# A scan layer and a mixture of experts on one core: dummy matmuls in the prologue, and another order of VectorE's, ScalarE's and GpSimd's work

## The chip, the core and the metric

One core of one Trainium2 chip. The metric is the device time of one execution in microseconds (us); before the change it is 429.55, the median of three runs (429.28 to 429.67).

## What is computed

The input `x` has 16 batches of 128 tokens with 256 channels. Two residual steps follow each other; cut to what matters:

```
def wkv(decay, first, k, v):            # per batch and channel, over 128 tokens
    # y_t = sum over the past of exp(k) v, decayed, over the same sum of exp(k)
def ffn(x):                             # 2048 tokens, 256 channels
    probs = softmax(x @ gate.T)         # 32 experts, top 8, those under 0.05 dropped, renormalised
    for e in range(32):
        g, u = split(x @ w_gu[e].T)     # 2 * 96
        out += (silu(g) * u) @ w_d[e].T * combine[:, e]
x = x + tanh(g_xattn) * wkv(decay, first, layernorm(x), ctx)
x = x + tanh(g_ffn) * ffn(layernorm(x))
```

## The kernel before

**Tiles.** The batches come in 8 pairs (256 tokens) for the scan and in 4 groups (512 tokens) for the experts; pairs 0 and 1 are group 0. The 32 experts with 96 inner channels are cut into 24 blocks (`NJ`) of 4 inner channels of every expert, so that a block fills 128 rows. Unit `n` is block `n % 24` for group `n // 24`; there are 96. Products are made from fp16 halves (high x high, low x high, high x low), so a projection of a unit (`gate_up`, L771) has 2 x 6 matmuls and its `down` (L796) 6.

**A pair's way.** Statistics of `x` (VectorE for pairs 0 and 1, L479; ScalarE for the others, L270 to L277), the scale on GpSimd (`pool_scale1`, L417 to L419), the norm on ScalarE (`act_norm1`, L292), transposed on TensorE (`pe_keys`, L722), the exponential on ScalarE (`act_exp`, L302, which needs a table load before it and another before the next SiLU). Then VectorE: values (L502), scan (L511), sums (L516), two reciprocals (L522), mix (L526), residual (L531, into `xT`). For the second norm: transposes (`pe_natural`, L734), statistics (`stats2`), scale (`pool_scale2`), norm (`act_norm2`, L311), transposes (`pe_normalised`, L742), the high half on ScalarE (`act_x_high`, L317) and the low half on VectorE (`dve_x_low`, L535). Projections of a group start when the low half is there.

**A unit's way.** Projection on TensorE, SiLU on ScalarE (L334), `dve_prod` (L582), `dve_h` (times the routing weight, L589), high half on ScalarE (`act_high`, L341), low half on VectorE (`dve_low`, L436), `down`. A ring of two PSUM buffers holds gates, of three the other halves. After the last unit of a group VectorE evacuates the accumulator (L598), which the next group's first `down` waits for.

**Weights.** Each block is loaded into a ring of four stages (SyncE), its high half is made by ScalarE (L263; for blocks that GpSimd finishes a second activation, L265), its low half by VectorE (`dve_weight_low`, L574) or, for the blocks in `POOL_LOWS`, by GpSimd (L431). The stage is free after the low half.

**Order.** Every engine has its instructions in one order, written out by hand, and semaphores between them. First comes a prologue, in which units 0 to 7 (`OPEN`) are projected for pair 0 alone (half 0). Then a loop over steps `m` from -8 to 95: steps -8 to -1 project units 0 to 7 for pair 1, step 0 and 1 have no projection, step `m` from 2 on projects unit `m + 6` and does `down(m)`. In step `m` VectorE does `dve_prod` of the step's projection, `dve_low(m + 1)`, a weight block, a piece of some pair's work and `dve_h(m + 3)`. `pair_at(m, two, even, odd)` says whether a pair's piece is due in step `m`: `two` is the offset for pair 2, and the base of pairs 2 and 3 is -6. So with an offset of 8 for odd pairs, the key transposes and the exponential of pair 3 are due in step 2; they stand ahead of that step's other work on TensorE and ScalarE. `routed_at` does the same for routing (logits on TensorE, L752; `dve_route_logits` from L543, the exponential L321, `dve_route_weights`, `dve_route_spread`, transposes L762, `act_comb` L327). GpSimd waits for `sums_ready`, counted up at each reciprocal, ahead of its weight blocks.

In the prologue TensorE begins with the key transposes of pairs 0 and 1, then waits for the residual of pair 0.

Of the kernel before, what the change touches and what calls it, by code (L numbers as in the profile page):

```python
# [11 lines left out]
P = 128  # L12
# [18 lines left out]
POOL_LOWS = (0, 1, 2, 3, 11, 12, 18, 19)  # L31
# [32 lines left out]
def rwkv_moe_kernel(nc, x, xt, ctx, params, gate_wt, weights, out):  # L64
    with ExitStack() as st:
# [111 lines left out]

        def routed_at(m, off):
            at = m - off + LEAD
            return at // NJ if at % NJ == 0 and 0 < at // NJ < NG else None  # L180
# [13 lines left out]
        def projected_at(m):  # L194
# [3 lines left out]
            return (m + LEAD, None) if OPEN <= m + LEAD < NU else None  # L198

# [144 lines left out]
        def _(act):  # L344
# [21 lines left out]
            act_stats1(act, ch, 3)  # L366
            act_norm1(act, 2)
            act_norm1(act, 3)
# [3 lines left out]
            weight_high(act, 4)  # L372
            weight_high(act, 5)
            act_silu(act, 0, 0)
            weight_high(act, 6)
            act_silu(act, 1, 0)
            weight_high(act, 7)
            act_silu(act, 2, 0)
            act_silu(act, 3, 0)
            act_norm2(act, 1)  # L380
            act_silu(act, 4, 0)
            act_x_high(act, 1)
            act_silu(act, 5, 0)
            act_silu(act, 6, 0)
            act_silu(act, 7, 0)
            act_route_exp(act, 0)
            for m in range(-OPEN, NU):
# [4 lines left out]
                if m == -3:  # L392
                    act_comb(act, 0)
                if (g := routed_at(m, 3)) is not None:
                    act_comb(act, g)
                if (unit := projected_at(m)) is not None:
                    act_silu(act, *unit)
                if 0 <= m + 1 < NU:
                    act_high(act, m + 1)
                if (p := pair_at(m, 15, 13, 21)) is not None:  # L400
                    act_norm2(act, p)
                if (p := pair_at(m, 16, 14, 22)) is not None:
                    act_x_high(act, p)
                if (p := pair_at(m, 12, 10, None)) is not None:
                    act_stats2(act, ch, p)
                if (p := pair_at(m, None, -7, -5)) is not None and p > 3:
                    act_stats1(act, ch, p)
                if (p := pair_at(m, None, -1, 0)) is not None and p > 3:
                    act_norm1(act, p)
                if OPEN <= m + 10 < NJ:  # L410
# [29 lines left out]
        def _(pool):  # L440
# [17 lines left out]
            pool_scale1(pool, ch, 3)  # L458
# [3 lines left out]
            pool_weight_low(pool, 3)  # L462
            pool_scale2(pool, ch, 1)
            for m in range(-OPEN, NU):
                if (p := pair_at(m, None, -7, -5)) is not None and p > 3:
                    pool_scale1(pool, ch, p)
                if (p := pair_at(m, 8, None, 15)) is not None and p < 4:
                    pool.wait_ge(sums_ready, KH * p + 2)
                    pool_weight_low(pool, 11 if p == 2 else 18)
                if (p := pair_at(m, 9, None, 16)) is not None and p < 4:  # L470
                    pool.wait_ge(sums_ready, KH * p + 3)
                    pool_weight_low(pool, 12 if p == 2 else 19)
                if (p := pair_at(m, 12, 10, 19)) is not None:
# [45 lines left out]
        def dve_inverse(dve, ch, kh, batches=slice(0, PAIR)):  # L519
            den = G[:, kh, batches, 0:T]  # L520
# [80 lines left out]
        def _(dve):  # L601
# [31 lines left out]
            dve_values(dve, ch, 1, 0)  # L633
            dve_scan(dve, ch, 1, 0)
            dve_stats2(dve, ch, 0)
            dve_values(dve, ch, 1, 1)
            dve_scan(dve, ch, 1, 1)
            dve_sums(dve, ch, 1, 0)
# [238 lines left out]
```

## Time and profile before

| | |
|---|---|
| median of three runs | 429.55 us (429.28 to 429.67) |
| the profiled execution | 429.59 us, its span 427.8 us |
| TensorE busy | 395.3 us, 92% of the span |
| VectorE busy | 314.0 us, 73% |
| ScalarE busy | 206.8 us, 48% |
| GpSimd busy | 36.5 us, 9% |
| chain that ended last | TensorE 77%, VectorE 16%, rest under 3% each |
| HBM | 42 GB/s over the span |

Busy times are shares of the whole span; a step of the work can have another bound than the whole. In timelines each row has its start and the duration of one instruction, or of a run of like ones (x count), and in brackets how long the engine had been idle before and for whom it waited. Matmuls overlap their successors, so their pace is read from start to start.

### The profile page before, as it was taken

The page shows a single profiled execution, that of the slowest core. Times are in us where ns is not written, and L with a number is a line of the kernel's source. Part 1 is how long each engine was busy: PE and PEld are TensorE (multiplying, and loading weights), DVE is VectorE, ACT ScalarE, POOL GpSimd, SP SyncE. Part 2 cuts the span into 40 slices and gives each one's busy share as a digit, 9 for nine tenths or more (in the row PEclk, how much of TensorE's full clock was granted, in tenths as well). Part 3 has the DMA queues.
Part 4 walks back from the last instruction along what each step waited for, and adds up shares of the span by engine and source line. Part 5 has one row for each costly group of instructions (what it writes and reads, how often), then busy time and mean ns, then how long its engine had stood idle before and what let it go on. Part 6 is the DMA issues. An engine that isn't in the chain of part 4 may idle for free.

```text
span 427.8 us, 5642 instructions
## 1 busy us (share of the span) xinstructions
PE 395.3 (92%) x2032; PEld 195.2 (46%) x2032; DVE 314.0 (73%) x566; ACT 206.8 (48%) x403; POOL 36.5 (9%) x60
## 2 busy tenths in 40 slices
PE   2159988899999999999999999999999999999996
PEld 1038843344454444444445444444444444444442
DVE  5999799999866897679656898679647555544555
ACT  5974586567558334445458334442244332233232
POOL 3550003213200000101100000100100000000000
PEclk9999999999999999999999999999999999999999
DMA  7824531336000010000000010000000010000001
GB/s 243 276 71 133 168 98 66 98 116 214 3 2 0 2 49 0 2 0 1 2 1 2 0 51 0 1 2 1 2 0 2 0 49 2 1 2 0 0 2 49
DMA packets 11452, 18.23 MB, mean 43 GB/s; under 512 B 1184, under 2 KB 7328, under 8 KB 11424
## 3 DMA queue, kind: packets, MB, share of 16 engines
q1 hardware_dynamic: 11136, 17.83, 12.8%
q8 instruction: 16, 0.26, 0.3%
q14 instruction: 12, 0.10, 0.1%
q10 hardware_dynamic: 288, 0.04, 0.1%
HBM read 15.77 MB, written 2.10 MB: 42 GB/s over the span
## 4 chain that ended last, share of the span: by engine, by line
PE 77%; DVE 16%; issue 2%; ACT 2%; DMA 1%; POOL 1%; DVEq 0%; POOLq 0%
PE ps_gate L771 25%; PE ps_up L771 25%; PE ps_acc L796 24%; DVE h_lo L436 3%; DVE G L522 2%; DVE hidden L582 2%; DVE w_lo L574 2%; DVE G L516 2%; DVE G L511 2%; DVE hidden L589 1%; DMA x_nat<-in_x 1%; PE ps_h L734 1%; DVE G L526 1%; PE ps_h L742 1%; PE ps_h L752 1%
## 5 line engine op out<-in xcount | busy, mean ns | idle before, releaser
L334 ACT ACTIVATE hidden<-ps_gate 128x512 f32<-128x512 f32 (+1 forms) x104 | 58.5, 564 | 190.3 <-PE ps_gate L771 190.1
L582 DVE TENSOR_TENSOR hidden<-hidden,ps_up 128x512 f32<-128x512 f32 (+1 forms) x104 | 66.8, 645 | 97.1 <-PE ps_up L771 85.7
L771 PE MATMUL ps_gate<-xn_hi,w_hi 128*128 128x512 f16 (+1 forms) x208 | 75.9, 365 | 2.2 <-DVE xn_lo L535 1.6
L796 PE MATMUL ps_acc<-h_hi,w_hi 128*128 128x512 f16 x192 | 72.8, 379 | 4.4 <-DVE h_lo L436 3.4
L771 PE MATMUL ps_gate<-xn_hi,w_lo 128*128 128x512 f16 (+1 forms) x208 | 76.0, 365 | 0.0
L771 PE MATMUL ps_gate<-xn_lo,w_hi 128*128 128x512 f16 (+1 forms) x208 | 76.0, 365 | 0.0
L771 PE MATMUL ps_up<-xn_hi,w_hi 128*128 128x512 f16 (+1 forms) x208 | 75.9, 365 | 0.0
L771 PE MATMUL ps_up<-xn_lo,w_hi 128*128 128x512 f16 (+1 forms) x208 | 75.9, 365 | 0.0
L771 PE MATMUL ps_up<-xn_hi,w_lo 128*128 128x512 f16 (+1 forms) x208 | 75.8, 365 | 0.0
L796 PE MATMUL ps_acc<-h_hi,w_lo 128*128 128x512 f16 x192 | 72.8, 379 | 0.0
L796 PE MATMUL ps_acc<-h_lo,w_hi 128*128 128x512 f16 x192 | 72.8, 379 | 0.0
L436 DVE TENSOR_TENSOR h_lo<-hidden,h_hi 128x512 f16<-128x512 f32 x96 | 68.9, 718 | 0.8 <-ACT h_hi L341 0.7
L589 DVE TENSOR_TENSOR hidden<-hidden,comb 128x512 f32<-128x512 f32 x96 | 66.0, 687 | 1.2
L341 ACT CAST h_hi<-hidden 128x512 f16<-128x512 f32 x96 | 58.5, 610 | 4.9 <-DVE hidden L589 4.9
L796 PEld LDWEIGHTS ps_acc<-h_hi,w_hi 128*128 128x128 f16 x192 | 18.8, 98 | 29.9 <-DVE h_lo L436 6.1
L771 PEld LDWEIGHTS ps_gate<-xn_hi,w_lo 128*128 128x128 f16 x208 | 20.5, 99 | 21.4
L771 PEld LDWEIGHTS ps_up<-xn_hi,w_hi 128*128 128x128 f16 x208 | 20.5, 99 | 21.3
L771 PEld LDWEIGHTS ps_up<-xn_lo,w_hi 128*128 128x128 f16 x208 | 20.5, 99 | 21.3
L771 PEld LDWEIGHTS ps_up<-xn_hi,w_lo 128*128 128x128 f16 x208 | 20.5, 99 | 21.3
L771 PEld LDWEIGHTS ps_gate<-xn_hi,w_hi 128*128 128x128 f16 x208 | 20.5, 98 | 21.3 <-POOL w_lo L431 1.9
L796 PEld LDWEIGHTS ps_acc<-h_hi,w_lo 128*128 128x128 f16 x192 | 18.8, 98 | 22.7
L771 PEld LDWEIGHTS ps_gate<-xn_lo,w_hi 128*128 128x128 f16 x208 | 20.5, 99 | 18.8
(112 smaller groups left out, 352.5 us busy)
## 6 DMA issues: line engine op xcount, KB each, us to landing
w_stage<-in_weights SPq DMA_DIRECT2D x24, 384.0 KB, 3.0
x_nat<-in_x SPq DMA_DIRECT2D x8, 256.0 KB, 5.4
ctxT<-in_ctx SPq DMA_DIRECT2D x8, 256.0 KB, 5.7
xT<-in_xt SPq DMA_DIRECT2D x8, 256.0 KB, 6.1
out_y<-xT SPq DMA_DIRECT2D x8, 256.0 KB, 2.1
gate_w<-in_gate ACTq DMA_DIRECT2D x1, 32.0 KB, 2.8
par<-in_params ACTq DMA_DIRECT2D x1, 4.0 KB, 2.4
```

Of the source, the lines that this page charges most:

```text
L334: nc.scalar.activation(hidden[:, n % HRING, columns(half)], ps_gate[:, e % 2, 0:width(half)], ACT.Silu, scale=GU_UNSCALE).then_inc(silu_re ...
L341: nc.scalar.copy(h_hi[:, n % SRING, :], hidden[:, n % HRING, :]).then_inc(hh_ready, 1)
L436: nc.vector.tensor_tensor(h_lo[:, n % SRING, :], hidden[:, n % HRING, :], h_hi[:, n % SRING, :], ALU.subtract).then_inc(hl_ready, 1)
L511: ch.link(nc.vector.tensor_tensor_scan(flat(G[:, kh]), flat(lam[:, kh]), flat(F[:, p % 2, kh]), 0.0, ALU.mult, ALU.add))
L516: ch.link(nc.vector.scalar_tensor_tensor(now, now, c_in[:, kh:kh + 1], F[:, p % 2, kh, :, 1:], ALU.mult, ALU.add))
L522: ch.link(nc.vector.reciprocal(den, den))
L526: ch.link(nc.vector.scalar_tensor_tensor(num, num, tg[:, 0:1], G[:, kh, 0:PAIR, 0:T], ALU.mult, ALU.mult))
L574: nc.vector.scalar_tensor_tensor(w_lo[:, j, :], w_stage[:, j % WRING, :], WSCALE, w_hi[:, j, :], ALU.mult, ALU.subtract).then_inc(wl_dve, 1)
L582: nc.vector.tensor_tensor(h, h, ps_up[:, e % 3, 0:width(half)], ALU.mult).then_inc(prod_ready, 1)
L589: nc.vector.tensor_tensor(h, h, comb[:, n // NJ % 2, :], ALU.mult).then_inc(h_ready, 1)
L771: last = nc.tensor.matmul(acc, w[:, j, col], xx[:, kh, tok], start=(kh == 0 and i == 0), stop=(kh == KH - 1 and i == 2))
L796: last = nc.tensor.matmul(ps_acc[:, m, :], w[:, j, col], h[:, n % SRING, :], start=(j == 0 and i == 0), stop=(j == NJ - 1 and i == 2), ski ...
```

## The change

TensorE gets dummy matmuls of 256 columns in the prologue, of the identity matrix read as fp16, into a PSUM buffer that nothing else uses then: 28 before the first transposes, 48 behind those of pair 1, 16 behind a new wait for `sums_ready` 2 (the second reciprocal of pair 0), 20 and 8 around the key transposes of pair 2. The second norm's statistics of pair 0 go ahead of pair 1's scan on VectorE. Pair 3's first norm (statistics, scale, norm) goes from the prologue to steps 0 and 1 (`first_norm_at`). Low half 4 goes from VectorE to GpSimd (so block 4 gets its second activation); low halves 5 to 7, products 0 to 5, the low half of pair 1 and its transposes change places, and the logits come after unit 7. In the loop, `h` and the halves of units 0 to 2 are made in steps -4 to 0 (`cast_at`), high halves 8 and 9 in steps -6 and -5, low halves from 13 on one step later (`low_at`), pair 2's first scan goes to the prologue and its second to step -5 (from 0), pair 2's second norm one step later, and the evacuation to the end of a group's last step's units in place of the start of the next step. Pair 1's first reciprocal is one instruction, so `sums_ready` counts one less. Leading blanks are cut here.

```diff
 
-POOL_LOWS = (0, 1, 2, 3, 11, 12, 18, 19)
+POOL_LOWS = (0, 1, 2, 3, 4, 11, 12, 18, 19)
...
+def first_norm_at(m, three, even, odd):
+    if m == three:
+        return 3
+    p = pair_at(m, None, even, odd)
+    return p if p is not None and p > 3 else None
+
+
...
+
+
+def cast_at(m):
+    if m < 2:
+        return {-3: 0, -2: 1, -1: 2}.get(m)
+    return m + 1 if m + 1 < NU else None
+
+
+def low_at(m):
+    for j in range(OPEN, NJ):
+        if j not in POOL_LOWS and m == (j - 9 if j < 11 else j - 8):
+            return j
+    return None
...
-    act_stats1(act, ch, 3)
+    weight_high(act, 4)
     act_norm1(act, 2)
-    act_norm1(act, 3)
     act_norm2(act, 0)
     act_exp(act, 2)
     act_x_high(act, 0)
-    weight_high(act, 4)
     weight_high(act, 5)
-    act_silu(act, 0, 0)
+    for n in range(4):
+        act_silu(act, n, 0)
     weight_high(act, 6)
-    act_silu(act, 1, 0)
+    act_silu(act, 4, 0)
     weight_high(act, 7)
-    act_silu(act, 2, 0)
-    act_silu(act, 3, 0)
+    act_silu(act, 5, 0)
     act_norm2(act, 1)
-    act_silu(act, 4, 0)
+    act_silu(act, 6, 0)
     act_x_high(act, 1)
-    act_silu(act, 5, 0)
-    act_silu(act, 6, 0)
     act_silu(act, 7, 0)
     act_route_exp(act, 0)
     for m in range(-OPEN, NU):
...
             act_exp(act, p)
         if m == -3:
             act_comb(act, 0)
+        if m in (-6, -5):
+            weight_high(act, OPEN + 6 + m)
         if (g := routed_at(m, 3)) is not None:
             act_comb(act, g)
         if (unit := projected_at(m)) is not None:
             act_silu(act, *unit)
-        if 0 <= m + 1 < NU:
-            act_high(act, m + 1)
-        if (p := pair_at(m, 15, 13, 21)) is not None:
+        if (n := cast_at(m)) is not None:
+            act_high(act, n)
+        if (p := pair_at(m, 16, 13, 21)) is not None:
             act_norm2(act, p)
-        if (p := pair_at(m, 16, 14, 22)) is not None:
+        if (p := pair_at(m, 17, 14, 22)) is not None:
             act_x_high(act, p)
-        if (p := pair_at(m, 12, 10, None)) is not None:
+        if (p := pair_at(m, 13, 10, None)) is not None:
             act_stats2(act, ch, p)
-        if (p := pair_at(m, None, -7, -5)) is not None and p > 3:
+        if (p := first_norm_at(m, 0, -7, -5)) is not None:
             act_stats1(act, ch, p)
-        if (p := pair_at(m, None, -1, 0)) is not None and p > 3:
+        if (p := first_norm_at(m, 1, -1, 0)) is not None:
             act_norm1(act, p)
-        if OPEN <= m + 10 < NJ:
+        if OPEN + 2 <= m + 10 < NJ:
             weight_high(act, m + 10)
...
     pool_weight_low(pool, 0)
     pool_weight_low(pool, 1)
     pool_scale1(pool, ch, 2)
-    pool_scale1(pool, ch, 3)
     pool_scale2(pool, ch, 0)
     pool.wait_ge(sums_ready, 3)
     pool_weight_low(pool, 2)
     pool_weight_low(pool, 3)
+    pool_weight_low(pool, 4)
     pool_scale2(pool, ch, 1)
     for m in range(-OPEN, NU):
-        if (p := pair_at(m, None, -7, -5)) is not None and p > 3:
+        if (p := first_norm_at(m, 0, -7, -5)) is not None:
             pool_scale1(pool, ch, p)
         if (p := pair_at(m, 8, None, 15)) is not None and p < 4:
-            pool.wait_ge(sums_ready, KH * p + 2)
+            pool.wait_ge(sums_ready, KH * p + 1)
             pool_weight_low(pool, 11 if p == 2 else 18)
         if (p := pair_at(m, 9, None, 16)) is not None and p < 4:
-            pool.wait_ge(sums_ready, KH * p + 3)
+            pool.wait_ge(sums_ready, KH * p + 2)
             pool_weight_low(pool, 12 if p == 2 else 19)
-        if (p := pair_at(m, 12, 10, 19)) is not None:
+        if (p := pair_at(m, 13, 10, 19)) is not None:
...
-def dve_inverse(dve, ch, kh, batches=slice(0, PAIR)):
-    den = G[:, kh, batches, 0:T]
+def dve_inverse(dve, ch, kh):
+    den = G[:, kh, 0:PAIR, 0:T]
...
+    dve_stats2(dve, ch, 0)
     dve_scan(dve, ch, 1, 0)
-    dve_stats2(dve, ch, 0)
     dve_values(dve, ch, 1, 1)
     dve_scan(dve, ch, 1, 1)
     dve_sums(dve, ch, 1, 0)
+    dve_x_low(dve, 0)
     dve_sums(dve, ch, 1, 1)
-    dve_inverse(dve, ch, 0, slice(0, 1))
-    dve_x_low(dve, 0)
-    dve_inverse(dve, ch, 0, slice(1, PAIR))
+    dve_inverse(dve, ch, 0)
+    dve_prod(dve, 0, 0)
     dve_inverse(dve, ch, 1)
+    dve_prod(dve, 1, 0)
+    dve_prod(dve, 2, 0)
     dve_mix(dve, ch, 0)
     dve_mix(dve, ch, 1)
     dve_residual(dve, 1)
-    dve_prod(dve, 0, 0)
-    dve_weight_low(dve, 4)
-    dve_stats2(dve, ch, 1)
-    dve_prod(dve, 1, 0)
-    dve_prod(dve, 2, 0)
     dve_prod(dve, 3, 0)
     dve_weight_low(dve, 5)
+    dve_stats2(dve, ch, 1)
     dve_prod(dve, 4, 0)
+    dve_prod(dve, 5, 0)
     dve_weight_low(dve, 6)
+    dve_weight_low(dve, 7)
     dve_x_low(dve, 1)
-    dve_weight_low(dve, 7)
-    dve_prod(dve, 5, 0)
     dve_prod(dve, 6, 0)
     dve_route_logits(dve, ch, 0)
     dve_values(dve, ch, 2, 0)
     dve_values(dve, ch, 2, 1)
     dve_prod(dve, 7, 0)
+    dve_scan(dve, ch, 2, 0)
     dve_route_weights(dve, ch, 0)
     for m in range(-OPEN, NU):
-        if m > 0 and m % NJ == 0:
-            dve_evacuate(dve, m // NJ - 1)
         if (g := routed_at(m, 0)) is not None:
             dve_route_logits(dve, ch, g)
-        if (p := pair_at(m, 17, 15, 23)) is not None:
+        if (p := pair_at(m, 18, 15, 23)) is not None:
             dve_x_low(dve, p)
-        if m == -1:
-            dve_low(dve, 0)
         if (unit := projected_at(m)) is not None:
             dve_prod(dve, *unit)
-        if m == -1:
-            dve_low(dve, 1)
-        if 2 <= m + 1 < NU:
+        if m in (-4, -3):
+            dve_h(dve, m + 4)
+        if m in (-3, -2):
+            dve_low(dve, m + 3)
+        if 3 <= m + 1 < NU:
             dve_low(dve, m + 1)
+        if m >= 0 and m % NJ == NJ - 1 and m + 1 < NU:
+            dve_evacuate(dve, m // NJ)
         if (g := routed_at(m, 0)) is not None:
             dve_route_weights(dve, ch, g)
         if m == 1 - OPEN:
             dve_route_spread(dve, ch, 0)
         if (g := routed_at(m, 1)) is not None:
             dve_route_spread(dve, ch, g)
-        if OPEN <= m + 9 < NJ and m + 9 not in POOL_LOWS:
-            dve_weight_low(dve, m + 9)
+        if (j := low_at(m)) is not None:
+            dve_weight_low(dve, j)
+        if m == 0:
+            dve_low(dve, 2)
         if (p := pair_at(m, None, 2, 9)) is not None:
             dve_values(dve, ch, p, 0)
             dve_values(dve, ch, p, 1)
-        if (p := pair_at(m, 1, 3, 11)) is not None:
+        if (p := pair_at(m, None, 3, 11)) is not None:
             dve_scan(dve, ch, p, 0)
-        if (p := pair_at(m, 6, 4, 12)) is not None:
+        if (p := pair_at(m, 1, 4, 12)) is not None:
...
-        if 0 <= m + 3 < NU:
+        if 2 <= m + 3 < NU:
...
+def pe_warm(pe, count):
+
+    spare = ident[:].bitcast(F16)
+    for _ in range(count):
+        nc.tensor.matmul(ps_gate[:, 1, 0:2 * P], spare[:, 0:P], spare, start=True, stop=True)
+
 @block.tensor
 def _(pe):
     pe.wait_ge(ident_ready, 1)
+    pe_warm(pe, 28)
     pe_keys(pe, 0)
     pe_keys(pe, 1)
+    pe_warm(pe, 48)
+    pe.wait_ge(sums_ready, 2)
+    pe_warm(pe, 16)
     pe_natural(pe, 0)
+    pe_warm(pe, 20)
     pe_keys(pe, 2)
+    pe_warm(pe, 8)
     pe_normalised(pe, 0)
     for n in range(OPEN):
         gate_up(pe, n, 0)
-        if n == 1:
+        if n == 4:
             pe_natural(pe, 1)
-        if n == 4:
+        if n == 6:
             pe_normalised(pe, 1)
-        if n == 6:
-            pe.wait_ge(gate_split, 1)
-            pe_logits(pe, 0)
-            pe_logits(pe, 1)
+    pe.wait_ge(gate_split, 1)
+    pe_logits(pe, 0)
+    pe_logits(pe, 1)
     for m in range(-OPEN, NU):
         if (g := routed_at(m, 0)) is not None:
             pe_logits(pe, PAIR * g)
...
-        if (p := pair_at(m, 12, 10, 19)) is not None:
+        if (p := pair_at(m, 13, 10, 19)) is not None:
             pe_natural(pe, p)
-        if (p := pair_at(m, 16, 14, 22)) is not None:
+        if (p := pair_at(m, 17, 14, 22)) is not None:
```

## Rows read from the trace of the kernel before

**Rows 1.** TensorE's waits over the whole span: total, times, longest.
```profile
PE ps_acc L796 <- DVE h_lo L436: 3.4, 5, 1.6
...
PE ps_h L734 <- DVE xT L531: 1.4, 2, 1.0
PE ps_acc L796 <- DVE xT L598: 1.0, 2, 0.5
```

**Rows 2.** The chain of waits: start, us, what (count).
```profile
29.85 1.28 PE ps_up L771 x6
...
34.45 0.66 PE ps_up L771 x6
...
107.17 1.29 PE ps_gate L771 x6
```

**Rows 3.** VectorE in three stretches: us, busy (instructions), granted clock, DMA.
```profile
26.30:41.40 15.10, 13.71 (x25) 1.00 0.39 114
41.40:58.00 16.60, 13.51 (x42) 1.00 0.40 136
64.40:107.60 43.20, 42.60 (x56) 1.00 0.38 121
```

**Rows 4.** Timeline, all engines, first pair's norm: start, us, engine, line [idle before].
```profile
20.14 1.11 PE L734 MATMUL ps_up<-ident,xT 128*128 128x128 f32 x4 [10.16 <-DVE xT L531]
...
21.72 0.76 DVE L479 BATCH_NORM_STATS2 st<-ps_up 128x6 f32<-128x256 f32 x2
...
24.66 1.02 ACT L311 ACTIVATE xn<-ps_up,nm,rs 128x256 f32<-128x256 f32 x2 [0.51 <-POOL nm L419]
...
26.88 0.59 ACT L317 CAST xn_hi<-ps_up 128x512 f16<-128x512 f32 x1 [0.47 <-PE ps_up L742]
...
28.41 0.37 PE L771 MATMUL ps_gate<-xn_hi,w_hi 128*128 128x256 f16 x1 [1.56 <-DVE xn_lo L535]
```

**Rows 5.** Timeline of VectorE, around the steps named.
```profile
33.04 0.95 DVE L574 SCALAR_TENSOR_TENSOR w_lo<-w_stage,w_hi 128x768 f16<-128x768 f32 x1
...
39.04 0.68 DVE L535 TENSOR_TENSOR xn_lo<-ps_h,xn_hi 128x512 f16<-128x512 f32 x1
...
41.41 0.29 DVE L543 TENSOR_REDUCE top<-ps_h 128x4 f32<-128x128 f32 x1
...
57.41 0.68 DVE L589 TENSOR_TENSOR hidden<-hidden,comb 128x512 f32<-128x512 f32 x1
...
64.39 0.68 DVE L582 TENSOR_TENSOR hidden<-hidden,ps_up 128x512 f32<-128x512 f32 x1
64.99 2.14 DVE L436 TENSOR_TENSOR h_lo<-hidden,h_hi 128x512 f16<-128x512 f32 x1
...
98.22 1.54 DVE L436 TENSOR_TENSOR h_lo<-hidden,h_hi 128x512 f16<-128x512 f32 x1
```

**Rows 6.** Timeline of ScalarE: table load to SiLU, statistics to next.
```profile
60.24 1.28 ACT L302 ACT_TABLE_LOAD   x1
...
63.69 0.60 ACT L334 ACTIVATE hidden<-ps_gate 128x512 f32<-128x512 f32 x1
...
100.76 0.42 ACT L270 ACTIVATE unread<-x_nat 128x256 f16<-128x256 f32 x1
...
103.15 0.84 ACT L263 ACTIVATE w_hi<-w_stage 128x768 f16<-128x768 f32 x1
```

**Rows 7.** Timeline of GpSimd: a `w_lo`, and a scale's first and last.
```profile
64.94 1.64 POOL L431 TENSOR_TENSOR w_lo<-w_stage,w_hi 128x768 f16<-128x768 f32 x1 [28.67 <-DVEq L521]
...
111.91 0.19 POOL L417 TENSOR_SCALAR ve<-dev 128x2 f32<-128x2 f32 x1 [7.03 <-ACTq L277]
...
112.96 0.20 POOL L419 TENSOR_TENSOR nm<-less,rs 128x2 f32<-128x2 f32 x1
```

**Rows 8.** Timeline of TensorE: key transposes of pair three, down 11.
```profile
58.03 0.60 PE L722 MATMUL ps_h<-ident,xn 128*128 128x128 f32 x4
...
100.85 0.38 PE L796 MATMUL ps_acc<-h_hi,w_hi 128*128 128x512 f16 x1
```

## The prediction

> **What bounds the kernel now.** Times are microseconds of the profiled execution, 429.59 as a whole (span 427.8, 1.8 around it); the median of the three runs is 429.55, so the sum needs no correction. A measurement of this kernel can tell about 0.2%, 0.86 us, from no change. I read the chain of waits first. From 107.17 on it is TensorE almost alone, groups of six 512-column matmuls at 1.29 each [rows 2]. So the end moves by what TensorE gains or loses before 107, plus its few later waits. TensorE's list of waits gives those: 3.4 on VectorE's `h_lo`, 1.4 on the residual before a transpose, 1.0 (two of 0.5) on VectorE's evacuation at two group boundaries [rows 1]. Between 64.4 and 107.6 VectorE is busy 42.60 of 43.20 [rows 3]: it sets the pace there and TensorE runs just behind. Before that it is not full: 13.71 of 15.10 and 13.51 of 16.60 [rows 3].
>
> **Dummy matmuls.** The granted clock reads 1.00 everywhere, but the matmuls tell two levels: six with 256 columns take 1.28 in the first projections and 0.66 three microseconds later [rows 2], 1.2 and then 2.4 GHz. The change keeps TensorE busy, so I take projections and transposes at the fast level from the start. That is some 21 matmuls at 0.11, 2.2 us. I book **nothing** for it: as the next parts show, TensorE then waits for weights and norms made by others. What counts is that four transposes take 0.60 [rows 8] in place of 1.11 [rows 4]. The dummies themselves (120 of 256 columns) cost nothing as long as each group ends inside a wait. The 16 behind the second reciprocal's signal (about 16.5) need 1.8 or 3.5 and the natural transposes start at 20.14; the 20 and the 8 behind fit into the waits ahead of 22.8 and 24 only at the fast level.
>
> **First pair's norm earlier.** Transposes end 0.5 earlier at 20.75, and the statistics stand ahead of the scan: they start at 20.8, not 21.72 [rows 4], so 0.9 earlier. ScalarE's norm goes from 24.66 to 23.74. Between it and the first projection lie 3.75 (24.66 to 28.41), of which 0.47 was ScalarE waiting for transposes [rows 4]; now these end under the exponentials. First projection: 23.74 + 3.28 = 27.0, 1.4 earlier. The two weight activations of block 4 now stand ahead of this, in the place of pair three's statistics, which took longer.
>
> **What eats that.** GpSimd makes `w_lo` 2, 3, 4 at 1.64 each [rows 7] once the sums of pair one are done, about 27.5: block 4 is ready at 32.4. VectorE does two reciprocals and three products until 32.05, and the mix behind them has two SBUF inputs. The row for this: `h_lo`, else 0.68, took 2.14 beside GpSimd's `w_lo` [rows 5, 7]. So mix starts at 32.4, 0.35 late. Mix 1.04, residual 0.61, product 0.33 (start to start, like the reciprocals' 1.78, as the same work ran in VectorE's timeline before), `w_lo` 5 at 0.95 [rows 5]: unit 5 starts at 35.4. Statistics (1.3), two products, `w_lo` 6: unit 6 runs from 38.25 to 39.6, with the transposes of pair one's norm behind it, two units later in the order than before. They end at 40.2, the cast at 40.85, and `xn_lo` of pair one, which VectorE has reached at 39.0, starts at 40.9 against 39.04 [rows 5]. VectorE idles 1.9. Product 6 and the logits' matmuls follow: routing starts at 42.4 against 41.41 [rows 5]. I reach the same from the windows: 26.1 + 13.71 + 0.8 (sums) - 0.95 (`w_lo` 4, now GpSimd's) + 0.35 + 1.9 + 0.7 (logits) = 42.6. The earlier start is gone.
>
> On SBUF: the Trainium skill, "SBUF — State Buffer", section Who interferes with whom, says that a VectorE instruction with two SBUF inputs and a GpSimd one that reads SBUF exclude each other for the whole instruction; by it mix waits for all of what is left of block 4, as in the row, and without it the sum would be 0.35 lower.
>
> **Second half projections.** Pair two's first scan moves into the wait for the exponential and `h` and `h_lo` 0 and 1 move ahead, so the idle 3.1 us of VectorE (16.60 - 13.51) are filled. The second scan (1.25) is in too. `h`(2) ends at 42.4 + 13.5 + 1.25 = 57.15; before it ran from 57.41 to 58.1 with that scan still ahead [rows 5]. VectorE is 2.2 ahead. Down 0 no longer waits for `h_lo`; downs 0 and 1 run from 54.6 to 57.2.
>
> **Pair three's norm, the step that decides.** It leaves the prologue and goes to steps 0 (ScalarE statistics, GpSimd scale) and 1 (norm), while its key transposes on TensorE stay ahead of everything in step 2. In step -1 ScalarE now also casts `h`(2), so the statistics can't start before 57.7. They take 2.4 (100.76 to 103.15 [rows 6]), GpSimd's three operations 1.25 (111.91 to 113.16 [rows 7]), the norm 1.1 (as for the first pair, 1.02 [rows 4]): key transposes at 62.6, against 58.03 with no wait [rows 8]. TensorE stands 5.4 us behind down 1. ScalarE then splits block 11 (1.5), loads a table, exponentiates, loads back (60.24 to 63.69, 3.45 [rows 6]): SiLU of unit 8 at 67.5. VectorE meanwhile waits 1.8 for `w_hi` 10, which stands behind the statistics, then 4 us for that SiLU, with `h_lo`(3) and all of pair two's reciprocals queued behind. Its product 8 starts at 68.15, against 64.39 [rows 5]: **3.75 late**.
>
> **What is recovered.** From there VectorE has the same work as before and no idle time to give. Its slack to TensorE is what it can lose unseen: least where no moved `w_lo` helps, at down 11, where `h_lo` ended at 99.76 and TensorE asked at 100.85 [rows 5, 8], 1.1. TensorE gets back the wait of 0.4 before the transposes of pair three (1.4 less 1.0 [rows 1]). So it leaves the stage 3.75 - 1.1 - 0.4 = 2.25 late. The evacuation, moved ahead of the other work of a group's last step, ends two microseconds before TensorE needs the accumulator: minus 1.0 as recorded, 1.3 with the restart; I take 1.15. Sum: 429.6 + 2.25 - 1.15 = **430.7**.
>
> Bounds. Each of GpSimd's scales (1.25 [rows 7]) may be held up by, or slip ahead of, one VectorE instruction; that is 0.5 either way at each of the two places where it counts. GpSimd's blocks 11, 12, 18, 19 may meet other instructions now: `h_lo` took 1.54 beside one [rows 5], so 0.9 either way for each of two. With the other sums, 429.3 to 432.2.
>
> **Rivals.** *The norm of pair three is hidden, faster.* If `h`(2) comes early enough, or TensorE reaches step 2 late enough, that the norm is there when its transposes are due, and unit 8 isn't held up, VectorE reaches product 8 at 57.15 + 5.1 (two `w_lo`, sums, two `h`, an `h_lo`) = 62.2, 2.2 before now. That shows at the end: 429.6 - 2.2 - 1.15 = 426.3. For it: ScalarE is busy only half of the time (48% of the span). Against it: it works in order, and what stands ahead of the statistics waits for VectorE. It decides if the keys' wait is under 2 us. Values in between come from a half-hidden chain: some 428.5 to 430.4, no change.
>
> *The clock falls in that wait, slower.* A wait of 1.6 [rows 1] left the 2.4 GHz intact, one of 10.16 was followed by slow transposes [rows 4]; 5.4 lies between. Then units 8 and 9 start at half speed, at most the 2.2 of the prologue: 432.9; since VectorE is then the later one, more likely 0.3: 431.0. The Trainium skill, "TensorE: Matmul & The Clock Gate", section HAM oscillation, has the clock fall back in idle gaps of such kind; by it this case would be the one to expect, with that same time.
>
> *The dummies run at 1.2 GHz, slower.* Then 48 and 16 of them last beyond 20.14, the 20 and 8 delay key and norm transposes, and the first projection comes at some 31 in place of 27: about 435. Against it: 28 run without a gap from 1.5 on, and the projections were at the fast level 4.4 us after the first of them.
>
> *The dummies do nothing.* If the clock stays low in the prologue without delaying anything, the first units take 0.65 more each; TensorE waits for `w_lo` 4 to 6 there anyway: 430.7 to 431.2, inside the forecast.
>
> **Chances.** Forecast 0.48 (a quarter of it below 430.4), norm hidden 0.24, half-hidden 0.10, clock falls 0.14, dummies slow 0.04. Faster by over 0.2% (below 428.7): 0.25 with the edge of the half-hidden. Within: 0.22. Slower (above 430.4): 0.53. Range 427.7 to 432.7: it leaves out the best of the hidden case and the slow dummies. The forecast's own range is 429.3 to 432.2.
>
> **What would show it.** First projection near 27.0 with six 256-column matmuls at 0.66; units 5 and 6 preceded by waits for VectorE's `w_lo`; `xn_lo` of pair one about 40.9; VectorE without gaps from routing to `h`(2); a wait of about 5 us of TensorE on the key transposes of pair three (L722) for ScalarE's `xn`; VectorE waiting some 4 us for SiLU 8; no wait on L598. No wait before those transposes, or one under 2 us, would prove the forecast wrong; so would product 8 before 64.

## The result, and the profile after

| | before | after |
|---|---|---|
| median | 429.55 us | 435.06 us (434.63 to 435.92, 4 runs) |
| ratio | | 1.0132 (95%: 1.0117 to 1.0147) |
| the profiled execution | 429.59 us | 435.92 us, its span 434.1 us |

The change costs 5.5 us. The direction was forecast, the size was not: 435.06 lies above the range. The profiled execution is 0.9 above the median, which matters below, since executions of this version differ from each other.

TensorE's waits (engine, line, released by: total, times, longest), the lines that answer to [rows 1]:

```profile
PE ps_h L741 <- ACT xn L312: 5.9, 1, 5.9
PE ps_up L761 <- ACT xn L331: 1.9, 1, 1.9
PE ps_gate L790 <- DVE w_lo L592: 1.8, 2, 1.5
...
PE ps_gate L790 <- DVE xn_lo L553: 1.6, 1, 1.6
...
PE ps_up L790 <- DVE hidden L600: 0.9, 1, 0.9
...
PE ps_acc L815 <- DVE h_lo L454: 0.2, 1, 0.2
```

3.4 of waits for `h_lo` have shrunk to 0.2, the two waits for the evacuation are gone, and one of 5.9 has come: the key transposes of pair three wait for the norm. Little `h_lo` in this list means, here, that TensorE itself is late.

The stretches (us, then busy time with instructions of TensorE, its weight loads, VectorE, ScalarE, GpSimd; granted clock; DMA share; GB/s):

```profile
24.00:26.00 2.00, 0.18 (x2) 0.00 (x0) 1.72 (x2) 1.01 (x3) 0.96 (x1) 1.00 0.00 0
26.00:28.00 2.00, 0.66 (x4) 0.42 (x4) 0.56 (x1) 1.99 (x5) 0.00 (x0) 0.76 0.02 4
28.00:32.00 4.00, 3.72 (x18) 2.71 (x19) 3.28 (x5) 1.75 (x3) 3.07 (x2) 0.50 0.09 28
32.00:36.00 4.00, 4.00 (x30) 3.23 (x29) 2.67 (x4) 0.98 (x3) 1.76 (x2) 0.76 0.78 234
60.00:64.00 4.00, 0.69 (x4) 0.10 (x1) 2.67 (x4) 3.19 (x11) 0.37 (x2) 1.00 0.54 190
64.00:68.00 4.00, 1.40 (x6) 1.06 (x7) 3.07 (x4) 2.92 (x5) 1.34 (x2) 0.58 0.29 105
68.00:72.00 4.00, 4.00 (x12) 1.48 (x11) 0.00 (x0) 3.94 (x7) 0.00 (x0) 0.57 0.00 0
72.00:76.00 4.00, 4.00 (x20) 1.84 (x19) 3.69 (x3) 3.23 (x7) 1.65 (x1) 1.00 0.15 41
```

The granted clock falls twice to the 1.2 GHz level: at the first projections (0.50 from 28 to 32) and behind the wait for pair three's norm (0.58 and 0.57). "Busy" hides it: TensorE is 4.00 of 4.00 busy from 68 to 72 and does 12 matmuls, where it does 20 from 72 to 76.

Timeline, first pair's norm (start, duration, engine, line, idle before), answering to [rows 4]:

```profile
20.79 0.76 DVE L497 BATCH_NORM_STATS2 st<-ps_up 128x6 f32<-128x256 f32 x2 [0.48 <-PE ps_up L753]
...
22.18 1.55 POOL L436 TENSOR_TENSOR rs<-ve,halfpow 128x2 f32<-128x2 f32 x1 [1.82 <-DVE ve L513]
23.81 1.15 POOL L437 TENSOR_TENSOR nm<-less,rs 128x2 f32<-128x2 f32 x1
24.99 1.02 ACT L331 ACTIVATE xn<-ps_up,nm,rs 128x256 f32<-128x256 f32 x2 [3.31 <-POOL nm L437]
...
28.28 0.37 PE L790 MATMUL ps_gate<-xn_hi,w_hi 128*128 128x256 f16 x1 [1.56 <-DVE xn_lo L553]
...
44.03 0.69 DVE L553 TENSOR_TENSOR xn_lo<-ps_h,xn_hi 128x512 f16<-128x512 f32 x1 [1.76 <-ACT xn_hi L337]
...
45.66 0.29 DVE L561 TENSOR_REDUCE top<-ps_h 128x4 f32<-128x128 f32 x1 [0.61 <-PE ps_h L771]
```

The statistics do start 0.93 earlier than in [rows 4], at the time forecast (20.8). But the norm comes at 24.99, 0.33 later than there: GpSimd's two tiny operations on 256 numbers take 1.55 and 1.15. Routing starts at 45.66, 4.25 later than in [rows 5].

Timeline, pair three's norm and unit 8, answering to [rows 5, 6, 8]:

```profile
59.91 0.68 DVE L607 TENSOR_TENSOR hidden<-hidden,comb 128x512 f32<-128x512 f32 x1
...
61.15 0.41 ACT L290 ACTIVATE unread<-x_nat 128x256 f16<-128x256 f32 x1
...
65.45 1.09 ACT L312 ACTIVATE xn<-x_nat,nm,rs 128x256 f32<-128x256 f32 x2 [1.08 <-POOL nm L437]
66.60 1.12 PE L741 MATMUL ps_h<-ident,xn 128*128 128x128 f32 x4 [5.91 <-ACT xn L312]
67.51 0.63 PE L790 MATMUL ps_gate<-xn_hi,w_hi 128*128 128x512 f16 x1
...
72.04 0.38 PE L815 MATMUL ps_acc<-h_hi,w_hi 128*128 128x512 f16 x1
72.31 0.69 DVE L600 TENSOR_TENSOR hidden<-hidden,ps_up 128x512 f32<-128x512 f32 x1 [4.77 <-PE ps_up L790]
...
75.93 0.38 PE L815 MATMUL ps_acc<-h_hi,w_hi 128*128 128x512 f16 x1
```

The order is the one forecast: `h`(2), statistics, scale, norm, transposes. Then unit 8 takes 4.53 (67.51 to 72.04) where two groups of six take 2.58 at full speed; its first nine matmuls are 0.63 long with starts 0.43 apart, against 0.22 at the full clock. Product 8 starts at 72.31, 7.9 later than in [rows 5]. Down 3 starts at 75.93; before it started at 67.19, so TensorE is 8.7 late there. At down 13 it is 7.6 late (117.24 against 109.60), and 7.6 less 1.3 for the evacuation are the 6.3 of the span.

### The profile page after: what moved, and what is told of

Same layout as the page of the kernel before. It is cut to its first block, busy times and chain, and to the rows that moved or that the text cites. A ratio compares the mean times of both kernels' runs of the same rounds, so it can differ in the third digit from the quotient of the medians.

```text
span 434.1 us, 5879 instructions
## 1 busy us (share of the span) xinstructions
PE 411.4 (95%) x2152; PEld 207.9 (48%) x2152; DVE 312.6 (72%) x564; ACT 207.2 (48%) x404; POOL 40.2 (9%) x61
## 4 chain that ended last, share of the span: by engine, by line
PE 87%; DVE 6%; ACT 2%; issue 1%; POOL 1%; DMA 1%; DVEq 0%; ACTq 0%; POOLq 0%
PE ps_gate L790 28%; PE ps_up L790 28%; PE ps_acc L815 28%; DVE G L540 1%; DVE hidden L600 1%; POOL rs L436 1%; PE ps_h L761 1%; DMA x_nat<-in_x 1%; PE ps_h L741 1%; PE ps_h L753 1%; DVE w_lo L592 1%; PE ps_h L771 1%; DVE G L529 1%; POOL nm L437 1%; DVE st L497 1%
```

## The experiments

All times are medians, with the ratio to the kernel before on the same chip.

**Pair three's norm early.** Only the place of this norm is changed in the kernel after: statistics and scale (the first pair of lines) and the norm.

```
-  first_norm_at(m, 0, -7, -5)
+  first_norm_at(m, -5, -7, -5)
-  first_norm_at(m, 1, -1, 0)
+  first_norm_at(m, -3, -1, 0)
```

> The changed kernel, but pair 3's first norm (statistics and scale in step -5, norm in step -3) instead of steps 0 and 1. If that norm is the main loss: no wait of TensorE before the key transposes of pair 3 (5.9 us in the changed kernel), no fall of the clock there, down 3 near 70 instead of 75.9, the whole near 429 to 430. If the loss comes from elsewhere (first projection late, order of the low halves), the wait goes but the time stays at 433 or more.

429.44 (428.27 to 430.52, 10 runs), 0.9998 [0.9987, 1.001]. The 5.9 wait is gone and 5.6 us with it; down 3 starts at 67.44. The late norm is the cause of the loss; the whole rest of the change, with the norm at this place, comes to no difference.

**The clock held through that wait.** Dummies behind down 1, started by SiLU 7 of the second half.

```
+  if m == 1:
+      pe.wait_ge(silu_ready, 2 * OPEN)
+      pe_warm(pe, 50)
```

> The changed kernel with 50 more dummy matmuls behind down 1, inside the 5.9 us wait for pair 3's norm; they add output-neutral work only. If the fall of the clock there costs what the rows show (unit 8 in 4.5 instead of 2.6 us, transposes 0.9 instead of 0.45), the whole comes to about 432.8, 2.3 less than the changed kernel's 435.06. If VectorE or ScalarE hold the next step anyway (SiLU 8 behind table loads), it stays within 0.7 of 435.

432.98, 1.0075 [1.006, 1.0091]: 2.1 less than the kernel after. Unit 8 takes 2.59 in its profile, at a granted clock of 1.00:

```profile
64.00:68.00 4.00, 3.55 (x23) 2.04 (x21) 2.23 (x4) 3.77 (x5) 0.18 (x1) 1.00 0.33 98
```

Not all of the 2.1 is the clock behind the wait. The profiled executions differ by 2.9, and 1.2 of that is there at routing, ahead of this edit: in this execution the matmuls are at full pace again from 31.4 on, in that of the kernel after from 33.9 on.

```profile
44.43 0.29 DVE L561 TENSOR_REDUCE top<-ps_h 128x4 f32<-128x128 f32 x1 [0.61 <-PE ps_h L771]
...
70.87 0.69 DVE L600 TENSOR_TENSOR hidden<-hidden,ps_up 128x512 f32<-128x512 f32 x1 [4.57 <-ACT hidden L354]
...
114.35 0.38 PE L815 MATMUL ps_acc<-h_hi,w_hi 128*128 128x512 f16 x1
```

From routing to product 8 it is 26.44 for 26.65, and from there to down 13 (114.35) 43.48 for 44.93. So the clock behind the wait costs 1.7: 0.2 up to product 8, 1.45 behind it.

**No dummies at all** (every `pe_warm` call out, and the `wait_ge(sums_ready, 2)` among them).

> The changed kernel without any dummy matmul and without the wait for the second reciprocal's signal. If the dummies are worth nothing, since the clock was at half speed again when the first projections came, the time stays within 0.5 of 435.06. If they help by faster transposes, it is 0.5 to 1 more; if they delay transposes, as much less.

435.97 (435.39 to 436.61), 1.0149 [1.0135, 1.0163]: 0.9 slower than with them in the median, but runs and intervals overlap, so that this is not clear of noise. In the profile the first projection comes at 29.09 and not 28.28: the transposes on its way run at half speed (1.11 for four, with 0.66).

**The evacuation's move alone**, in the kernel before.

```
-  if m > 0 and m % NJ == 0:
-      dve_evacuate(dve, m // NJ - 1)
...
+  if m >= 0 and m % NJ == NJ - 1 and m + 1 < NU:
+      dve_evacuate(dve, m // NJ)
```

> The kernel before with one part of the change: VectorE's evacuation moved from the start of a group's first step to behind the low half in the last step of the group before. If the waits of 0.5 at two boundaries are all of it, 429.55 falls by 1.0 to 1.3, to 428.3 to 428.5. If VectorE's wait for the half-done signal delays other work there, no gain.

428.23, 0.9968 [0.9955, 0.998]: 1.3 gained, and no wait on the evacuation in the profile.

**Statistics behind the scan again**, on top of the first experiment.

```
-  dve_stats2(dve, ch, 0)
   dve_scan(dve, ch, 1, 0)
+  dve_stats2(dve, ch, 0)
```

> The kernel of the run with pair 3's norm early, with one part undone: the statistics of pair 0's second norm again behind pair 1's first scan. If their early place is worth nothing because GpSimd's scale is then blocked by two scans of VectorE (2.77 us for it in the changed kernel, 1.5 before), ScalarE's norm of pair 0 starts within 0.4 of where it does now and the whole stays within 0.6 of 429.4. If the early place is worth what it moved (0.9 us), the norm starts 0.9 later and the whole is near 430.3.

428.33 (427.83 to 428.96), 0.9972 [0.996, 0.9983]: 1.1 faster. Undoing a part that was to start the first projections earlier starts them earlier (27.66, with 28.13 in the first experiment). Of the 1.1, only 0.4 to 0.5 is there between executions whose mean granted clock over the whole span is equal (427.83 to 428.06 against 428.27 and 428.49 at 0.999 or 1.00, 428.6 to 428.96 against 429.08 to 429.44 at 0.996); the rest is that four of the first experiment's ten were at 0.992, and none of these. This is called the fifth kernel below. GpSimd's rows in it, and the scan beside them:

```profile
22.83 0.80 POOL L436 TENSOR_TENSOR rs<-ve,halfpow 128x2 f32<-128x2 f32 x1 [2.65 <-DVE ve L513]
...
23.11 1.23 DVE L529 TENSOR_TENSOR_SCAN G<-lam,F 128x516 f32<-128x516 f32 x1
...
23.71 0.62 POOL L437 TENSOR_TENSOR nm<-less,rs 128x2 f32<-128x2 f32 x1
```

In the kernel after:

```profile
22.02 1.23 DVE L529 TENSOR_TENSOR_SCAN G<-lam,F 128x516 f32<-128x516 f32 x1
22.18 1.55 POOL L436 TENSOR_TENSOR rs<-ve,halfpow 128x2 f32<-128x2 f32 x1 [1.82 <-DVE ve L513]
...
23.73 1.23 DVE L529 TENSOR_TENSOR_SCAN G<-lam,F 128x516 f32<-128x516 f32 x1
23.81 1.15 POOL L437 TENSOR_TENSOR nm<-less,rs 128x2 f32<-128x2 f32 x1
...
119.82 0.69 POOL L436 TENSOR_TENSOR rs<-ve,halfpow 128x2 f32<-128x2 f32 x1
120.59 0.20 POOL L437 TENSOR_TENSOR nm<-less,rs 128x2 f32<-128x2 f32 x1
```

The last two rows show the durations without a scan: 0.69 and 0.20. An operation that starts inside a scan does not end before it: `rs` at 22.18 ends 0.48 behind the scan's end (23.25), and both `nm` end with their scan's (24.96, and 24.33 in the fifth kernel). `rs` at 22.83, which starts 0.28 ahead of a scan, takes 0.80 and ends inside it. So both orders meet scans; the new one lets `rs` start just behind the start of one.

**The new loop with the old prologue.** The kernel before, with scan (2, 0) at the prologue's end and every change inside the loops; the norm of pair three stays in the prologue.

> The prologue of the kernel before (its order, pair 3's norm in it, no dummies, low half 4 on VectorE) with the loop of the changed kernel (h and halves 0 to 2 early, pair 2's scans earlier, low halves from 13 one step later, evacuation earlier). If the loss lies in the prologue and in pair 3's norm and the new loop is a gain, VectorE starts the loop about 2.5 us further on and the whole is 425.0 to 427.0. If the new loop gives only the evacuation's 1.3, it is 428.2.

425.32 (425.14 to 425.44), 0.9899 [0.9885, 0.9914]. The loop's order with this scan is worth 4.2, 1.3 of it the evacuation. The loss is all in the prologue's order and in the norm that left it.

**That with dummies in the prologue's waits:** 28 and 48 around the key transposes, 28 behind the second reciprocal's signal, then 18, 18 and 14 ahead of each next group of transposes and the first projection.

> The kernel of the run before this one with dummy matmuls in all waits of the prologue, also between the norm's transposes and the first projection, so that the clock is at 2.4 GHz there. If nothing waits for the first projections (VectorE and GpSimd hold them back), it is the same within 0.5; if TensorE's 2.2 us of slow projections count, up to 2 less.

425.0 (424.84 to 425.06), 0.9891 [0.9875, 0.9908]: the fastest kernel of this study, 4.6 below the one before. The projections run at full speed from 28.07, and that brings only 0.3, since VectorE's work sets their pace.

**The late norm alone** in the new loop (pair three's statistics and norm out of the prologue, to steps 0 and 1).

> The kernel with the old prologue and the new loop, with pair 3's first norm alone moved to steps 0 and 1 as in the change. If that part is the main loss in itself, it costs 5 to 8 us here, with a wait of about 5 us before the key transposes of pair 3. If it only hurt together with the late prologue, under 2.

431.4 (430.43 to 432.39, 6 runs), 1.0041 [1.0027, 1.0054]: 6.1 slower than the loop without it. The same wait comes (a line of its list of waits, and two of its stretches):

```profile
PE ps_h L744 <- ACT xn L312: 5.4, 1, 5.4
```

```profile
60.00:64.00 4.00, 1.81 (x7) 1.20 (x8) 3.07 (x4) 2.93 (x5) 0.94 (x2) 0.51 0.32 99
64.00:68.00 4.00, 4.00 (x14) 1.50 (x12) 0.16 (x1) 3.96 (x6) 0.00 (x0) 0.64 0.00 0
```

So the wait does not hang on the rest of the change.

**The norm at steps -5 and -3** in the fastest kernel, as in the first experiment.

> The kernel with the old prologue, the new loop and the dummies in all waits (425.0), with pair 3's first norm out of the prologue, to steps -5 and -3 where ScalarE waits for TensorE. If only the place in steps 0 and 1 was the trouble, it stays within 0.5 of 425.0, with no wait before pair 3's key transposes. If taking 2.4 us of statistics out of the prologue is worth something by itself, up to 1 less.

426.09, 0.9914: 1.1 slower than in the prologue, which was not expected. TensorE then waits 1.7 for `h_lo` at down 3, where it waited 0.8. The profile shows why that place costs more: the norm's statistics and the norm itself stand ahead of SiLUs on ScalarE, VectorE waits 0.20 and 0.41 for two of these where it waited for none, and product 8 comes at 63.77 instead of 62.86.

**Sums first** (`dve_sums(dve, ch, 1, 1)` ahead of `dve_x_low(dve, 0)`, on the fifth kernel).

> The kernel with pair 3's norm early and the statistics behind the scan (428.33), with one more part undone: the second sums of pair 1 again ahead of the low half of pair 0. In the changed order VectorE stands idle for 1.7 us before that low half with those sums queued behind it, and GpSimd's low halves 2 to 4 start behind them. If that idle time is what the order of the prologue costs first, the first reciprocal and GpSimd start 0.8 earlier and the whole is 427.4 to 427.8. If low halves 5 and 6 are held up by something else, it stays at 428.3.

428.96, but twelve runs lie in three clusters: 427.4 to 427.6, 428.7 to 429.0, 430.0 to 430.2. Their mean granted clocks are 0.999 to 1.00, 0.996 and 0.992. Inconclusive as a time of the kernel: where the clock stayed, it is 0.5 below the fifth kernel (427.35 to 427.56 against 427.83 to 428.06), at 0.996 it is not below it. Its profile shows the fall:

```profile
28.00:30.00 2.00, 2.00 (x14) 1.58 (x14) 1.43 (x1) 1.40 (x2) 2.00 (x2) 0.70 0.16 20
30.00:32.00 2.00, 2.00 (x12) 1.40 (x10) 1.63 (x2) 0.38 (x1) 2.00 (x2) 0.50 0.73 233
```

The clock fell in the midst of the projections in this execution, though not in that of the fifth kernel.

**`w_lo` 4 on GpSimd** in the fastest kernel (4 into `POOL_LOWS`, its `dve_weight_low` out).

> The kernel with the old prologue, the new loop and the dummies in all waits (425.0), with low half 4 made by GpSimd as in the change. If giving it away relieves VectorE (0.87 us) and GpSimd is early enough there, the whole is 424.2 to 424.8. If GpSimd's three low halves in a row come too late for unit 4 or block VectorE's mix, it is 425.0 or more.

425.1, 0.9891: no difference.

**Dummies up to the first projection** in the kernel after: 28 for 16, 20 for 8, 14 new ones behind the norm's transposes.

> The changed kernel with more dummies in the prologue: 28 for 16 after the second reciprocal's signal, 20 for 8 ahead of the norm's transposes, 14 new ones between these and the first projection. If the clock falls in the waits of 1.9 and 1.6 us ahead of the first projection and VectorE, whose products stand between the reciprocals, waits for the slow projections, the time falls by 1.5 to 2.5, to 432.5 to 433.5, and its scatter to under 0.6. If the slow projections cost nothing, it stays at 435.1.

434.16 (432.98 to 434.39), 1.0095 [1.0081, 1.0108]: 0.9 faster, where 1.5 to 2.5 was expected, and a spread of 1.4 instead of under 0.6, with a mean clock of 0.991 or 0.992 in all five: this spread is not the clock's. In its profile the clock is 1.00 up to 36:

```profile
28.00:32.00 4.00, 3.97 (x38) 3.44 (x36) 3.82 (x5) 2.40 (x4) 3.17 (x2) 1.00 0.12 31
32.00:36.00 4.00, 3.75 (x31) 2.60 (x28) 3.90 (x8) 1.65 (x4) 1.67 (x2) 1.00 0.74 245
```

and VectorE reaches

```profile
43.60 0.29 DVE L561 TENSOR_REDUCE top<-ps_h 128x4 f32<-128x128 f32 x1 [0.61 <-PE ps_h L771]
```

With the same work and the first projection only 0.1 earlier (28.18), routing starts 2.06 earlier than at 45.66. From first projection to routing it takes 15.4, where it took 17.4. These 2.0 are what the half clock cost between the two profiled executions; the first is the slowest of its kernel and the second the fastest of its own, so the medians show less of it. The wait of 5.9 and the low clock behind it are still there.

**The clock held in the fifth kernel and in the sums-first kernel**, by the same dummies.

> The kernel of e5 (the change with pair 3's norm early and the statistics behind the scan) with the dummies up to the first projection. If e5's scatter (427.83 to 428.96) is the clock's, this one lies at 427.8 to 428.2 with a scatter under 0.6; if not, it scatters as before.

> The kernel of e10 (e5 with the second sums of pair 1 ahead of pair 0's low half again) with the same dummies up to the first projection. If e10's scatter (427.35 to 430.23) is the clock's, this one lies at 427.0 to 427.6 with a scatter under 0.6. If VectorE's idle time with the sums queued behind it counts, it is 0.5 to 0.9 under e13.

428.59 and 428.16: against 428.33 no gain, against 428.96 0.8. Both are above what was expected (427.8 to 428.2 and 427.0 to 427.6). The spread falls from 2.9 to 1.0 in the second and stays at 0.9 in the first, for 1.1; under 0.6 was expected. What is left comes with a load (a row of the second, the sums-first kernel):

```profile
21.37 0.84 ACT L283 ACTIVATE w_hi<-w_stage 128x768 f16<-128x768 f32 x1 [3.12 <-DMA w_stage<-in_weights]
```

In the kernel after ScalarE waits 0.70 at this place. So the same load, behind the same ones in its queue, is there up to 2.3 later, and the new order puts pair two's norm behind it.

**Block 4's high half back behind the first cast** (on the sums-first kernel with the clock held).

> The kernel of e14, with ScalarE's high half of block 4 again behind pair 0's high half instead of ahead of pair 2's first norm. If the landing of block 4's load, which differs from execution to execution, delays pair 2's norm, its key transposes and, through the dummies and the exponential, pair 0's norm, the scatter falls under 0.5 and the time to 426.8 to 427.6. If the scatter is something else, it stays at 427.5 to 428.5.

428.85 (428.77 to 429.12, 11 runs), 0.9983. The spread is down to 0.35, so the load was its source, but the time is 0.7 worse, where up to 1.6 better was expected: these activations now stand ahead of SiLU 0, for which VectorE waits 1.9.

**Residual of pair one ahead of products 0 to 2** (on that).

> The kernel of e15, with both reciprocals, mix and residual of pair 1 again ahead of the products of units 0 to 2. If the late residual (34.65 against 31.76 in e7) makes pair 1's second norm and the routing late, this gains 1 to 2 over e15 and comes to 425.3 to 426.3. If the place of the low halves 5 to 7 and of unit 6 hold the norm back anyway, it gains under 0.3.

428.38, 0.9967: 0.5 better, where 1 to 2 were expected. The residual is 2.0 earlier (32.95 for 34.99), routing only 0.3 (43.74 for 44.08), as the statistics behind it still wait for transposes after unit 4.

**Pair one's norm at its old place in every engine's order** (on that; transposes behind units 1 and 4).

> The kernel of e16, with pair 1's second norm again as in the kernel before: its transposes behind units 1 and 4 (not 4 and 6) on TensorE, its statistics behind product 0 and its low half ahead of low half 7 on VectorE, ScalarE's norm and cast to match. If this order is what is left of the loss, VectorE's wait of 1.8 us for the cast goes, routing starts near 41.5 to 42.0 instead of 43.7, and the whole comes to 426.0 to 426.8. If GpSimd's late low halves 2 to 4 are the rest, it stays over 427.5.

429.39 (427.84 to 430.94, 12 runs), 0.999 [0.9975, 1.0005]: 426.0 to 426.8 was expected, and it is in clusters again (427.8 to 428.0, 429.3 to 429.7, 430.9). TensorE reaches the transposes long before the residual:

```profile
33.73 1.12 PE L755 MATMUL ps_h<-ident,xT 128*128 128x128 f32 x4 [2.94 <-DVE xT L551]
34.63 0.42 PE L792 MATMUL ps_gate<-xn_hi,w_hi 128*128 128x256 f16 x1
34.85 0.42 PE L792 MATMUL ps_gate<-xn_lo,w_hi 128*128 128x256 f16 x1
```

It waits 2.9, and the next unit runs at half speed. A part put back by itself brings its own wait.

## Why the prediction was too low

The wait that was to decide came nearly as forecast. What failed are two terms. TensorE's clock was booked at nothing twice, at the first projections and behind that wait, and cost 2.0 and 1.7 in the profiled executions. GpSimd's scale of the first pair was carried over at 1.5 and took 2.8.

**The evacuation and the loop's order: right.** No wait on the evacuation is left; alone it gives 1.3, where 1.15 was booked. With the norm in place the loop's order gives 4.2 in all.

**Dummy matmuls: the clock's level missed.** Forecast was the fast level from the start. The transposes on the way do run fast, but TensorE then waits 1.9 and 1.6, and six 256-column matmuls take 1.28 again. Booking nothing for it was near the truth in the old order (0.3). In the new one it was not, as VectorE there does products ahead of pair one's mix:

```profile
31.14 0.42 DVE L600 TENSOR_TENSOR hidden<-hidden,ps_up 128x256 f32<-128x256 f32 x1 [0.44 <-PE ps_up L790]
...
33.70 0.42 DVE L600 TENSOR_TENSOR hidden<-hidden,ps_up 128x256 f32<-128x256 f32 x1 [0.25 <-PE ps_up L790]
35.20 0.42 DVE L600 TENSOR_TENSOR hidden<-hidden,ps_up 128x256 f32<-128x256 f32 x1 [1.08 <-PE ps_up L790]
35.54 1.00 DVE L544 SCALAR_TENSOR_TENSOR G<-G,tg 128x256 f32<-128x256 f32 x2
```

This timeline of VectorE (kernel after) has 1.8 of waits for TensorE's half-speed units, and the mix starts at 35.54 instead of 32.4. With the clock held there are none, and it starts at 33.41. GpSimd's block 4, which the forecast has the mix wait for, is done at 33.76, long before 35.54. The rival "the dummies do nothing" priced the clock at up to 0.5; it cost 2.0 in the profiled executions, and the medians differ by 0.9.

**First pair's norm earlier: wrong from GpSimd on.** The statistics came at the time forecast. The scale was carried over as it stood before, 1.5 for its last two operations, and they take 2.78. The sum let `mix` wait for GpSimd's block 4 and did not apply the same the other way round, to a tiny operation that starts inside a scan. The Trainium skill, "SBUF — State Buffer", section Who interferes with whom, has a VectorE instruction with two SBUF inputs and a GpSimd one that reads SBUF exclude each other. The trace agrees for operations that start inside a scan: 1.55 for 0.69, and 1.15 for 0.20, ending with it. The first projection came 1.3 later than forecast.

**What eats that: the main miss.** Routing was to come 1.0 later and came 4.25 later. Of the 3.25 between, 1.3 is the late first projection, and 2.0 are the clock: from the first projection to routing the forecast has 15.4, the kernel after takes 17.4, and with the clock held it is 15.4 again, in the fifth kernel too (27.66 to 43.07). So VectorE's path in this stretch was right. Its wait for the cast ahead of pair one's low half was to be 1.9 and is 1.76.

**Second half projections: right.** From routing to the end of `h`(2) 14.75 was forecast; it took 14.93 (45.66 to 60.59).

**Pair three's norm: right in mechanism.** A wait of 5.4 was forecast, 5.9 came; VectorE's wait for `w_hi` 10 was to be 1.8 and is 1.7, that for unit 8 was to be 4 and is 4.8. From `h`(2) to the transposes it took 6.0 for 5.45, GpSimd's scale again (1.9 for 1.25; its last operation, 0.83 for 0.20, stood beside a `w_lo` of VectorE). The wait does not need the rest of the change: the late norm alone costs 6.1 in the new loop.

**The clock falls in that wait: a rival that happened, at the wrong price.** It had 0.14 and 0.3 us, as VectorE was held to be the later one. With unit 8 at half speed, product 8 waits for TensorE's last matmuls, and down 3 is 8.7 late: TensorE is the later. Holding the clock gives back 1.7 in the profiles and 2.1 in the medians, nearer to the upper end that the rival had, 2.2, than to 0.3. The Trainium skill, "TensorE: Matmul & The Clock Gate", section HAM oscillation, lets the clock fall back in idle gaps; the trace agrees, at 0.58 and 0.57 behind 5.9 us of waiting.

**What is recovered: 0.3 for 1.5.** Product 8 is 7.9 late and TensorE at down 13 7.6. VectorE's lateness could not vanish in a slack to TensorE, since TensorE was later still (8.7 at down 3). With the clock held product 8 is 6.5 late and down 13 4.75: 1.7 recovered. So this term was right but for the clock.

The forecast's sum, mended with these, for the profiled execution: product 8 was 4.15 later than forecast (3.25 at routing, 0.2 to `h`(2), 0.55 to the transposes, 0.15 from there), 1.2 less was recovered, and the evacuation gave 0.15 more. That is 5.2, and 430.7 + 5.2 = 435.9. The median lies 0.9 lower, as executions differ in the clock's fall. Of the 5.2, 2.0 are the clock at the first projections (in the 3.25), and 1.35 stand for the clock behind the wait (1.2 and 0.15). The experiment gives 1.7 for the latter, since with the clock held 0.2 more is recovered than the 1.5 forecast.

**What stays open.** The new prologue's order, with the norm early and the clock held, ends at 428.2 to 428.6 and with the old one at 425.0. The norm's place is 1.1 of it, as shown with the old prologue; that it costs as much in the new one was not run. That half a reciprocal used to fill VectorE's wait before pair one's low half (residual 31.76, with 32.95 for the best of the new orders) and that the logits stand one unit later now are argued from the timelines, not run.

## What to carry to other kernels

When work is moved behind a step that an in-order engine must pass, follow it to its last consumer and ask who stands in front of *that*: one norm moved out of the prologue cost 6.1, more than all the rest of the reordering brought. Price a wait of TensorE twice, as the wait and as half-speed matmuls behind it, and add the second where the next consumer waits for TensorE's last matmul. And a tiny GpSimd operation that starts inside a VectorE scan is to be priced with what is left of the scan. Where executions of one kernel differ in their mean clock, compare those of equal clock: 1.1 between two medians was 0.4 to 0.5 of order and the rest clock.

## What the hardware showed that was not expected

The granted clock at the first projections differs from execution to execution of one kernel. It shows as clusters about 1.3 apart (427.4 to 427.6, 428.7 to 429.0, 430.0 to 430.2), with mean granted clocks of 0.999 to 1.00, 0.996 and 0.992. The new loop with the old prologue has 0.3 and 0.2 between its runs; the kernel before itself has up to 1.1 in 17 runs, all at 0.999 or 1.00. With dummies in the waits and the load of block 4 off the path, the spread is 0.35 in the new one.

The two waits on the way to the first projections, with four transposes between them, do not tell whether the clock falls. After 1.9 and 1.6 (kernel after) it was at 0.50. After 0.9 and 1.6 (second experiment) it was at 0.50 too, but after 0.8 and 1.6 (first) and after 0.5 and 1.6 (fifth kernel) it stayed at 1.00, and after 0.6 and 1.6 (sums first) it fell in the midst of the projections.

A GpSimd operation on 128x2 elements took 0.69 without a scan beside it, 0.80 when it started 0.28 ahead of one, and 1.55 when it started 0.16 into one; another took 0.20, 0.62 and 1.15, the last two up to the end of the scan. The load of block 4 (384 KB) was awaited until 19.1 in one kernel and until 21.4 in another.
